# Attention key and value jobs put two to a period, first key slots in three loads, first score ahead of its maxima

## What was changed

The lists of periods are altered: K and V jobs of later heads stand two to a period, V jobs of the first batch are a little later at the end, and the first eight K jobs come two or more periods later. The slots of group 0 are loaded in three stretches (1024, 1024 and 2048 keys) where there were four of 1024, and 4 of the transfers of the first are issued by ScalarE's queue. The small exponential that brings ScalarE's table of exponentials in is moved from ahead of the loop to period -15. Period -1 keeps two of its four units; the other two, and the first two of period 0, come behind the scores of step 0.

```diff
-V0_PERIODS = (-17, -16, -15, -14, -13, -12, -11, -10)
-K1_PERIODS = (-8, -7, -6, -5, -3, -2, 1, 3)
-K_PERIODS = (-4, -3, 0, 1, 4, 6, 8, 10)
-V_PERIODS = (19, 21, 23, 25, 26, 35, 39, 44)
+V0_PERIODS = (-17, -16, -15, -14, -13, -11, -9, -7)
+K1_PERIODS = (-6, -5, -4, -3, 0, 1, 3, 5)
+K_PERIODS = (-4, -4, 0, 0, 4, 4, 9, 9)
+V_PERIODS = (21, 21, 25, 25, 30, 30, 39, 39)
...
-        s_slots0 = [sem(f"s_first_slots{c}") for c in range(4)]
+        s_slots0 = [sem(f"s_first_slots{c}") for c in range(3)]
...
+        FIRST_KEYS = ((0, 1024), (1024, 2048), (2048, NK))
+
+        def first_slots(q, c, part):
+
+            lo, hi = FIRST_KEYS[c]
+            q.wait_ge(s_k_high if part == "h" else s_k_parts, hi // 512)
+            for j in range(GH):
+                for n in range(len(KSL)):
+                    if KSL[n] == part:
+                        q.dma_start(stack[slot_rows(j, n), 0, j % 2, lo:hi].bitcast(F32),
+                                    kparts[part][DH * j:DH * j + DH, lo:hi]).then_inc(s_slots0[c], 16)
+
         def wait_loaded(eng, g, half):
             if g == 0:
-                for c in (2 * half, 2 * half + 1):
+                for c in (0, 1) if half == 0 else (2,):
                     eng.wait_ge(s_slots0[c], SPI)
...
-                for c in range(4):
-                    ks = slice(1024 * c, 1024 * c + 1024)
-                    for part, made in (("h", s_k_high), ("l", s_k_parts)):
-                        sp.wait_ge(made, 2 * c + 2)
...
+                first_slots(sp, 0, "h")
+                for c in range(1, 3):
+                    first_slots(sp, c, "h")
+                    first_slots(sp, c, "l")
...
+                    if c == 2:
+                        first_slots(act, 0, "l")
-                act.activation(rec[:, 0, 0:1], ve[:, 0:1], ACT.Exp)
...
+                    if k == K0 + 3:
+                        act.activation(rec[:, 0, 0:1], ve[:, 0:1], ACT.Exp)
...
-                    if g == 0 and u % 16 == 0:
+                    if g == 0 and u in (0, 16, 32):
                         pe.wait_ge(s_slots0[u // 16], SPI)
...
+                    if k < 0:
+                        for n in units[0:2]:
+                            maximum_unit(n)
+                        continue
                     for half in range(2):
                         s = 2 * k + half
-                        for n in units[2 * half:2 * half + 2]:
+                        for n in units[2 * half:2 * half + 2] if s else ():
                             maximum_unit(n)
                         if 0 <= k < KEND:
                             score_start(s)
                             for j in (0, 2, 1, 3):
                                 mm = score(s, j)
                             mm.then_inc(s_scores, 1)
+                        for n in [*units_of(-1)[2:4], *units[0:2]] if s == 0 else ():
+                            maximum_unit(n)
```

## The computation

```python
x = x + xattn(layernorm(x), ctx)      # 16 heads of 16, 256 queries on 4096 keys a batch, softmax
x = x + attn(layernorm(x))            # local window + random features
x = x + ffn(x)                        # grouped attention, norm, 8 experts (top 2), norm

def xattn(q, ctx):
    qh, kh, vh = (q @ Wq + bq), (ctx @ Wk + bk), (ctx @ Wv + bv)   # split in 16 heads
    attn = softmax(qh @ kh.T / sqrt(16))
    return (attn @ vh) @ Wo + bo
```

## Baseline

| what | profiled execution |
|---|---|
| time; span | 800.58 us; 798.8 us |
| TensorE, weight load busy | 695.7 us, 427.6 us |
| VectorE, ScalarE, GpSimd busy | 539.4 us, 481.0 us, 97.2 us |
| max of one unit (L641, VectorE) | 448 times 685 ns |
| max of two units (L647, VectorE, group 0) | 32 times 1217 ns |
| one exponential (L577, ScalarE) | 256 times 1025 ns |
| granted TensorE clock, 40 to 60, 60 to 80, 80 to 90, 90 to 360 us | 0.91, 0.82, 0.52, 1.00 |

### Profiler output for the unedited kernel

The page is one execution under the profiler, slowest core; times in us unless marked ns, Lnnn a source line. Parts: engine busy times, 40 slices in busy tenths (PEclk is TensorE's granted clock), DMA queues, the critical chain, the costliest instruction groups (busy, mean ns, idle before and its releaser), DMA issues. The chain is left out here.

```text
span 798.8 us, 15515 instructions
## 1 busy us (share of the span) xinstructions
PE 695.7 (87%) x6228; PEld 427.6 (54%) x6228; DVE 539.4 (68%) x1048; ACT 481.0 (60%) x654; POOL 97.2 (12%) x166
## 2 busy tenths in 40 slices
PE   5894999999999999999999987389998549859995
PEld 4641555655556555556555555256664435448883
DVE  6695798877788777888894048776664668654223
ACT  3521687777777777777788946565654346641322
POOL 1204300013200122100007002100000020030000
PEclk9998799999999999999999999599999768977998
DMA  8669066425644354345610000330000033000000
GB/s 300 114 105 143 21 80 80 55 34 73 80 55 51 56 80 64 45 55 80 86 55 2 2 2 0 112 113 1 2 2 1 1 108 104 2 15 1 1 1 26
DMA packets 24254, 44.06 MB, mean 55 GB/s; under 512 B 9016, under 2 KB 17464, under 8 KB 21492
## 3 DMA queue, kind: packets, MB, share of 16 engines
q1 hardware_dynamic: 23352, 42.56, 29.8%
q10 hardware_dynamic: 832, 0.53, 0.2%
HBM read 17.13 MB, written 0.52 MB: 22 GB/s over the span
## 5 line engine op out<-in xcount | busy, mean ns | idle before, releaser
L641 DVE TENSOR_REDUCE mx<-ps 128x1 f32<-128x512 f32 x448 | 282.5, 685 | 61.1 <-PE ps L753 60.4
L577 ACT ACTIVATE PT<-ps 128x1024 f32<-128x1024 f32 x256 | 259.8, 1025 | 58.6 <-PE ps L771 58.0
L787 PE MATMUL ps<-PT,Vg 128*32 128x256 f32 x2048 | 160.7, 392 | 0.9 <-issue 0.7
L753 PE MATMUL ps<-stack,QSx 48*128 48x512 f32 x512 | 139.5, 502 | 6.7 <-DVE mx L647 3.2
L771 PE MATMUL ps<-QTx,stack 50*128 50x256 f32 x1024 | 116.0, 289 | 4.8 <-ACT QTx L596 2.5
L771 PEld LDWEIGHTS ps<-QTx,stack 50*128 50x128 f32 x1024 | 104.8, 189 | 21.5 <-ACT PT L577 8.3
L753 PEld LDWEIGHTS ps<-stack,QSx 48*128 48x128 f32 x512 | 55.3, 186 | 106.2 <-DVE mx L641 51.7
L787 PEld LDWEIGHTS ps<-PT,Vg 128*32 128x32 f32 x2048 | 42.3, 108 | 36.8 <-ACT PT L577 2.5
L1290 PE MATMUL ps<-identb,big 128*128 128x128 bf16 x464 | 37.6, 233 | 22.9 <-PEq L1009 12.5
L1519 DVE TENSOR_REDUCE Qg<-ps 128x2 f32<-128x512 f32 x64 | 41.3, 684 | 15.8 <-PE ps L1322 15.2
L1453 ACT ACTIVATE Vg<-ps 128x1024 bf16<-128x1024 bf16 (+2 forms) x40 | 35.5, 892 | 23.4 <-PE ps L1290 20.8
(11 more groups left out here) (283 smaller groups left out, 857.9 us busy)
## 6 DMA issues: line engine op xcount, KB each, us to landing
stack<-kpt SPq DMA_DIRECT2D x168, 128.0 KB, 4.6
ctxn<-in_ctx_dram SPq DMA_DIRECT2D x8, 512.0 KB, 9.8
ctxT<-in_L_ffn_w_dram SPq DMA_DIRECT2D x8, 512.0 KB, 7.6
big<-in_L_ffn_w_dram SPq DMA_DIRECT2D x8, 512.0 KB, 7.3
stack<-kpt SPq DMA_DIRECT2D x48, 64.0 KB, 2.4
kpt<-in_L_attn_Wqkv_w_dram SPq DMA_DIRECT2D x1, 768.0 KB, 4.9
X<-in_x_dram SPq DMA_DIRECT2D x1, 512.0 KB, 4.6
out_dram<-X SPq DMA_DIRECT2D x2, 256.0 KB, 2.1
```

What stands on the lines that cost most here:

```text
L577: act.activation(PTs[s % 4], ST[s % 2], ACT.Exp, scale=SCALE).then_inc(s_probs, 1)
L641: dve.tensor_reduce(mx[:, g % 2, u % 8, u // 8:u // 8 + 1], max_bank(n), AX.X, ALU.max).then_inc(s_max_reduced, 1)
L753: pe.matmul(max_bank(n), QSx[t, g % 2, r // 2, :], stack[t, g % 2, r // 4, 512 * c:512 * c + 512], start=True, stop=True).then_inc(s_max_s ...
L787: mm = pe.matmul(ACC[32 * j:32 * j + 32, 0:L], Vg[:, g % 2, v0:v0 + 32], PTs[s % 4][:, L * j:L * j + L], start=(t == 0), stop=(t == SPG - 1))
```

## Forecast, written ahead of the run

It took VectorE's pace and a 6.32 us TensorE stop to bound the kernel before about 77 us, dense TensorE to 420 us; about 6.5 us from the start, 1 from pairs, perhaps 1 or 2 from the clock gave 793.5 us, range 787 to 801.

## On the chip

Run time went down by 0.94%.

The changed kernel took 795.01 us (median of 4 runs, 793.78 to 797.62), the kernel before 802.17 us beside it (4 runs, 800.82 to 804.37): 0.9906 of the time, 95% interval 0.9882 to 0.9931. The profiled execution of the change is the slowest of its four, 797.62 us with a span of 795.9 us.

What follows compares the result with a forecast made beforehand.

Steps and rivals of the forecast that it cites:

- the start: Before about 77 us: stop returned, table load and first score, less two K jobs, sum to about 6.5 us gained.
- the pairs: Dense periods, 77 to 420 us: 2 us of switching hidden in 24 pairs, VectorE losing about half; counted 1 us gained.
- the 5 us feared: Job-free periods in the dense stretch: VectorE holds each to 2.74 us, costing 0.22 us in 24 more periods.
- Full return of the stop: TensorE's wait at the fifth of the first K jobs: 6 of its 6.32 us expected back.
- the table load: Start of the kernel: moving the load of ScalarE's exponential table was expected to give another 1 us.
- The first score ahead of its units: Ahead of the first exponential at 81.62 us: four maxima of 0.685 us no longer stand, worth 1.5 us.
- The K jobs that moved behind the units: Two K jobs more fall into the dense periods and cost 2.1 us.
- The clock was expected to dip less: Around 80 us: a smaller dip of the clock may add 1 or 2 us of gain.
- The strongest way to lose: VectorE idles through double jobs, then slows job-free periods, 5 us; a new slot wait eats the start's gain: 805 us.

## Afterwards

### Why the time was forecast rightly and the reasons were not

**The main cause: the K and V jobs put two together.** These jobs are TensorE's matmuls that make the keys and values of later heads. With the two lists of pairs alone the old kernel took 795.56 us, 0.9888 of its time, which is as much as the whole change gains (795.01 us, 0.9906). In all kernels with pairs 326.3 to 326.5 us pass from the copy of the first group's output to that of the last, in the old kernel and with the start's changes alone 332.6. The forecast of 793.5 us with a range of 787 to 801 held, but by a sum of two terms that were both wrong: it gave the start, the stretch before about 77 us in which only the first group's maxima are formed, 6.5 us and the pairs 1. That one error made up for the other is luck.

**The pairs were priced at 1 us; they gave 6.2.** TensorE works in periods of four units (a unit is 512 keys' scores and their largest, formed by VectorE) and two steps (exponentials and sums of the group before); the jobs stand between them. The forecast gave the second job of a pair 0.1 us of saved switching and let VectorE lose nearly as much, since four maxima of 0.685 us, 2.74 us, exceed the 2.52 us of a period without a job. Both figures were wrong. A K job alone delays TensorE's next unit by 1.05 us, a pair by 1.92; for V it is 1.09 and 1.99: 0.18 to 0.19 us a pair. VectorE's rows show it too, in the changed kernel at 197 us and in the old one at the same time:

```profile
197.23 7.55 DVE L649 TENSOR_REDUCE mx<-ps 128x1 f32<-128x512 f32 x12 [1.87 <-PE ps L761]
```

```profile
197.06 5.04 DVE L641 TENSOR_REDUCE mx<-ps 128x1 f32<-128x512 f32 x8 [1.04 <-PE ps L753]
```

It idles 1.87 us at a pair and 1.04 us at a single job. And twelve maxima in 7.55 us are 0.63 us each: recorded durations of neighbours overlap, so the mean of 685 ns isn't the pace. Four in 2.52 us is TensorE's pace, the period without a job. Where TensorE waits for VectorE instead, eight take 4.88 us, 0.61 us each:

```profile
76.37 4.88 DVE L649 TENSOR_REDUCE mx<-ps 128x1 f32<-128x512 f32 x8 [1.93 <-PE ps L761]
```

VectorE therefore keeps up in the longer runs without jobs, and the 5 us feared there never existed. TensorE's weight loads show the visits: waits that come once a visit to the jobs halved, from 23 to 12 times. In the old kernel and then in the changed one, from 92 to 420 us (who waited for whom, total us, times, longest):

```profile
PEld ps L753 <- ACT Vg L608: 9.5, 23, 0.4
PEld ps L812 <- DVE mx L641: 9.5, 23, 0.4
```

```profile
PEld ps L761 <- ACT Vg L616: 4.9, 12, 0.4
PEld ps L820 <- DVE mx L649: 4.9, 12, 0.4
```

These weight loads wait while TensorE still works, so their sum isn't the gain. Summed over TensorE's timeline from 100 us on, each up to the next unit, the small jobs take 53.7 us in the old kernel and 50.2 with the pairs alone: 3.5 us. About 2.5 more came from half-periods (two units and a step) without a job. At each of the six changes of group in the old kernel one of them lasts 1.87 us instead of 1.24, for there VectorE also forms a group's final maxima; with the pairs four of the six are gone. In the changed kernel VectorE does that work while TensorE does a V pair, from 174.66 us on.

That it is pairing, and not the places alone, was tried: with one job in each of two neighbouring periods, in the same stretches, the kernel took 802.5 us, 0.9991 of the old one (0.9957 to 1.0025), jobs cost 1.06 us again, and the stretch from the first copy to the last shrank by only 1.9 us.

**The start was priced at 6.5 us; the changed kernel's trace shows none of it at the first output copy.** The mechanism was there. TensorE's stop of 6.32 us ahead of the fifth of the first K jobs came from GpSimd, which waited for the next group's slots (the copies of the keys that TensorE reads). They landed at 67.52 us instead of 73.73, GpSimd no longer waited for them, the stop went, the first exponential came at 77.14 us instead of 81.62. Three steps of the sum failed.

- Full return of the stop: 6 us forecast from it, and 1 us from moving the load of ScalarE's exponential table into the loop. The units of the first group ended 2.8 us earlier (73.80 against 76.61 us), not 7. VectorE's idle time of 6.93 us at the stop went, but the four K jobs now stand among units at half clock and take 2.07 us each, and VectorE idles 0.32, 0.80, 0.80 and 1.26 us there, 3.2 us in all. The old kernel's row at the stop, and two of the changed kernel's at K jobs:

```profile
73.09 3.49 DVE L647 TENSOR_REDUCE mx<-ps 128x2 f32<-128x1024 f32 x3 [6.93 <-PE ps L753]
```

```profile
66.66 2.36 DVE L655 TENSOR_REDUCE mx<-ps 128x2 f32<-128x1024 f32 x2 [0.80 <-PE ps L761]
...
70.28 3.49 DVE L655 TENSOR_REDUCE mx<-ps 128x2 f32<-128x1024 f32 x3 [1.26 <-PE ps L761]
```

  Of the 1 us from the table load 0.3 came: four transfers now issued by ScalarE held it for 2.3 us in the chain that makes the keys, so the first unit began at 29.11 us against 29.40, and the load then cost 0.9 us inside the loop.
- The first score ahead of its units, priced at 1.5 us, saves nothing that can be measured. With only that undone the kernel took 795.96 us, the first exponential came 3.0 us later, and period 2, the third pair of steps, began at 88.56 us against 88.99. The units that the score overtakes must still be done before step 1.
- The K jobs that moved behind the units, priced at 2.1 us for two. One of them runs in the stretch at half clock and delayed the next unit by 2.00 us there (80.66 to 82.66 us), not 1.05. With the four overtaken units, 4 x 0.6 = 2.4 us at the pace of VectorE's rows there, that is 4.4 of the 4.5 us by which the first exponential was early. Period 2 began at 88.99 us, against 89.08; the other of the two K jobs follows at 1.05 us, and the first output copy came 1.1 us later than in the old kernel.

By time alone the start's part isn't quite nothing: with the pairs undone the kernel was 1 to 5 us under the old one (0.9961, 0.9935 to 0.9988). Its trace is 0.5 us ahead at the first copy. On top of the pairs it can't be measured: 0.9906 with it and 0.9888 without. How much of this is a clock that differs from run to run stays open: of the changed kernel's four executions the fastest, 793.78 us, was granted 0.940 over its whole length, the slowest, 797.62 us, 0.934.

**The clock was expected to dip less; in the trace of the changed kernel it dipped more.** There the granted clock is 0.52 from 56 to 70 us and 0.50 from 75 to 89 us, in the old kernel 0.85 from 56 to 79 and 0.50 from 80 to 89. Among the units the half clock goes with the 3.2 us above. With the same code up to there and the pairs undone, the clock was 0.69 from 56 to 70 us, and the units ended 1.9 us earlier, 0.5 of which their first already had. With the matmul of each of the first group's units done twice, it stayed at 1.00 up to 70 us, and VectorE never idled at the K jobs. The time of that kernel, 796.14 us, shows no gain: the doubled matmuls cost something at the first units, TensorE idled 3.3 us for the last maxima, and the clock fell behind them. The stretch behind the units matters too: with the K jobs taken out of periods 0 to 3, it stayed at half clock until 98 us and the kernel took 799.04 us.

The strongest way to lose that was named, a VectorE that idles at pairs and then can't catch up, together with a new wait behind the slots, did not happen: VectorE does idle 1.87 us at a pair, but the periods behind it take 2.52 us and not 2.74, and GpSimd's first wait for a slot is gone.

### What to carry to other kernels

Where a dense loop is broken by small jobs, count visits, not jobs alone: two together saved 0.18 us of TensorE's time at every pair here, and 6.2 us in all with the better places. Take the pace of an engine from the length of a merged row over its count, not from the mean duration of one. Before counting a stall as a gain, follow the trace to the point where the next resource sets the pace (here period 2): an instruction that starts early is worth nothing if the work it overtook stands right behind it. And price a job by the clock that is granted where it will stand: a K job delayed what followed by 1.05 us at one place and by 2.00 at another.

### What the hardware showed

- With K jobs moved out of the way, TensorE was busy by its records for all of 21.00 us from 75 to 96 us and was still granted 0.50, 1.2 GHz. It did only units, scores and sums; the K job at 96.32 us still took 2.08 us, and behind it the clock was 2.4 GHz. In the changed kernel it rose behind the K job at 86.98 us, in the old one behind that at 87.07. But a K job isn't enough: in the changed kernel those at 57.41, 60.57, 63.72 and 80.66 us ran at half clock and left it there, and with the first score put back behind its units the clock was up before its K job at 87.51 us. The Trainium skill (TensorE: Matmul & The Clock Gate, "The HAM clock gate") says that the slow clock is the default and that activity releases it; these rises came amid work, which agrees, and these 21 us show that a TensorE that a profile calls busy can still stand at the slow clock. Why the clock rose where it did wasn't tried.
- Four transfers of 64 KB issued from ScalarE took 2.61 us of its queue, and ScalarE did nothing between 19.79 and 22.07 us, though the K result that it took up next had been ready by 20.23 us. The Trainium skill (DMA: Bandwidth & Descriptors, "Issuing engines are not separate DMA queues") says that issuing from several engines saves only the issue time, which it calls usually small beside the transfer. Here that time was 0.65 us each, against a median of 4.3 us from issue to landing, and it was moved onto an engine that was needed.
